# Two gated attention and mixture-of-experts layers: routing weights spread by DMA through DRAM

## The diff under test

The rows reach the partitions by DMA. `wT` has 8 unsplit rows; the SP queue stores them to a scratch tensor in DRAM and loads each row back, broadcast to 128 partitions, into a ring of four buffers. The spread matmuls, the copies from PSUM, the split of the weights and the matrix of ones are gone. `spread_first(k)` and `spread(j)` stand in the SP queue's list between the loads of the experts' weights.

```diff
+NWB = 4
...
-        wT = sb("wT", [2 * NE, B, T], F32R)
+        wT = sb("wT", [NE, B, T])
+        wscr = [nc.dram_tensor(f"wscr{k}", (NE, T), F32, kind="Internal").ap() for k in range(2 * B)]
...
+            def spread(j):
+                if NWB <= j < 2 * NE + NWB:
+                    sp.wait_ge(s["mult_done"], j - NWB + 1)
+                if j >= 2 * NE + NWB:
+                    sp.wait_ge(s["xwlo_done"], j - 2 * NE - NWB + 1)
+                sem_in, _ = spread_at(j)
+                sp.dma_start(wb[j % NWB][:, :], wscr[j // NE][j % NE:j % NE + 1, :].to_broadcast([P, T])).then_inc(sem_in, 16)
+
+            def spread_first(k):
+                sp.wait_ge(s["wT_done"], k + 1)
+                sp.dma_start(wscr[k], wT[:, k % B, :]).then_inc(s["wscr_in"], 16)
+                sp.wait_ge(s["wscr_in"], 16 * (k + 1))
+                for j in range(k * NE, k * NE + NWB):
+                    spread(j)
+
             for i in range(NE + NE + 1):
...
+                if i == NRAW + NE:
+                    spread_first(0)
+                    for j in range(NWB, NE):
+                        spread(j)
+                    spread_first(1)
                 if i >= NRAW:
                     p = i - NRAW
                     sp.wait_ge(s["conv0"] if p < NE else s["conv1"], p + 1 if p < NE else p - NE + 1)
...
+                if i >= NRAW + NE and i - NRAW < 2 * NE - NWB:
+                    spread(NWB + i - NRAW)
+            spread_first(2)
+            for j in range(2 * NE + NWB, 3 * NE):
+                spread(j)
+            spread_first(3)
+            for j in range(3 * NE + NWB, 4 * NE):
+                spread(j)
...
             def down(u):
...
-                if c == 0:
-                    pe.wait_ge(s["wb_done"], j + 1)
+                if c == 0 and j < 2:
+                    pe.wait_ge(s["vsel_read"], min(4 + 2 * j, SCH))
+                if c == 0 and j >= 2:
+                    pe.wait_ge(s["mult_done"], j - 1)
...
-                if u % CH0 == 3 and u // CH0 + 1 < 2 * NE:
-                    spread(u // CH0 + 1)
...
-                if u % CH0 == 3 and u // CH0 + 1 < 2 * NE:
-                    spread_in(u // CH0 + 1)
...
             def weigh(j):
                 dve.wait_ge(s["down_done"], CH0 * (j + 1))
-                dve.wait_ge(s["wb_done"], j + 1)
+                dve.wait_ge(*spread_at(j))
...
             def xw_make(w):
-                dve.wait_ge(s["wb1_ps"], w + 1)
-                if w >= 2:
-                    dve.wait_ge(s["gu_done"], used(w - 2))
-                dve.tensor_tensor(xw[w % 2][:, :], bank[5][:, :], xnT[:, w // NE, :], ALU.mult).then_inc(s["xw_done"], 1)
+                dve.wait_ge(*spread_at(2 * NE + w))
+                dve.tensor_tensor(wb[w % NWB][:, :], wb[w % NWB][:, :], xnT[:, w // NE, :], ALU.mult).then_inc(s["xw_done"], 1)
...
-            dve.wait_ge(s["mult_done"], 2 * NE - 1)
+            weigh(2 * NE - 1)
             xw_make(0)
-            weigh(2 * NE - 1)
```

More of the change, by code:

```diff
@@ L36 @@
 for _name, _w in (("ident", P), ("ones", P), ("heads", P), ("hmask", H), ("rank", NE), ("power", TB), ("parts", 2),
-                  ("pick", SCORES), ("vmask", SCH * VW), ("spread", NE * P)):
+                  ("pick", SCORES), ("vmask", SCH * VW)):
     AT[_name] = _n
@@ L40 @@
 NCONST = _n
-EARLY, KEPT = AT["pick"], AT["spread"]
+EARLY, KEPT = AT["pick"], NCONST
 B1 = NE * CH0
@@ L76, in constants @@
     a[0:2, AT["parts"]:AT["parts"] + 2] = [[0, -1], [1, 1]]
-    for e in range(NE):
-        for r in (e, NE + e):
-            a[r, AT["spread"] + e * P:AT["spread"] + (e + 1) * P] = 1
     return a
@@ L122, in by_pool, with build @@
     return v % 2 == 0 and v < 2 * U1 - 2
-def build(nc, const, x, ctx, attn_w, cols, rows, tail_row, router_w, b2_twice, w1, w2, gate_up_w, down_w, out):
+def build(nc, const, x, ctx, attn_w, cols, rows, tail_row, router_w, b2, w1, w2, gate_up_w, down_w, out):
     with ExitStack() as stack:
@@ L154, in build @@
         wr_sb = sb("wr_sb", [P, 2, NE])
-        b2x2 = sb("b2x2", [2 * NE, C])
+        b2_sb = sb("b2_sb", [NE, C])
         ctxT = sb("ctxT", [P, B * S])
@@ L200, in build @@
         wt = sb("wt", [P, TB, NE])
-        wsplit = sb("wsplit", [P, TB, 2, NE], F32R)
-        wT = sb("wT", [2 * NE, B, T], F32R)
-        spreadr = sb("spreadr", [2 * NE, NE * P], F32R)
+        wT = sb("wT", [NE, B, T])
+        wscr = [nc.dram_tensor(f"wscr{k}", (NE, T), F32, kind="Internal").ap() for k in range(2 * B)]
         a_in = [sb(f"a_in{i}", [P, HID]) for i in range(NRAW)]
@@ L213, in build @@
         hlo = [sb(f"hlo{i}", [P, T], F32R) for i in range(NH)]
-        wb = [sb(f"wb{i}", [P, T]) for i in range(2)]
+        wb = [sb(f"wb{i}", [P, T]) for i in range(NWB)]
         prodbuf = sb("prodbuf", [P, 2 * T])
         prod = [prodbuf[:, i * T:(i + 1) * T] for i in range(2)]
-        spread_raw = prodbuf[0:2 * NE, :]
-        xw, sg = wb, prod
+        sg = prod
         xwhi = [sb(f"xwhi{i}", [P, T], F32R) for i in range(2)]
         xwlo = [sb(f"xwlo{i}", [P, T], F32R) for i in range(2)]
-        names = """const_in const2_in const3_in x0_in x1_in ctx_in raw0_in raw1_in vec_in row_in tail_in bias_part bias_set small_in spread_set
+        names = """const_in const2_in x0_in x1_in ctx_in raw0_in raw1_in vec_in row_in tail_in bias_part bias_set small_in
             wt_ps wt_done cx_ps cx_done kv_ps kmax_done kexp_done ksm_done v_done kc_ps kvt_done m2_ps m2_done
@@ L225, in build @@
             veps_done rstd_done xn_done xnT_ps xnT_done q_ps qsub_done qexp_done mchain qsm_done qT_ps qT_done y_ps x_done
-            split_hi split_lo lg_ps rsub_done rexp_done wfirst w_done wT_ps wT_done b2_ps acc_init
-            conv0_hi conv0 up_done gelu_done hi_done lo_done down_done wb_ps wb_done mult_done accum_done
+            split_hi split_lo lg_ps rsub_done rexp_done w_done wT_ps wT_done b2_ps acc_init
+            conv0_hi conv0 up_done gelu_done hi_done lo_done down_done wscr_in mult_done accum_done
             back_ps qt_ps qt_done sc_ps sub_done p_done pt_ps pt_done pv_ps o_done oT_ps oT_done chain
-            conv1_a conv1_hi conv1 gu_done silu_done hm_done hmhi_done lo_pool lo_vector dn_done wb1_ps xw_done xwhi_done xwlo_done
+            conv1_a conv1_hi conv1 gu_done silu_done hm_done hmhi_done lo_pool lo_vector dn_done xw_done xwhi_done xwlo_done
             moe_done fin_ps ahead_done result_done out_done""".split()
@@ L232, in build, with spread_at @@
         w_in = [sem(f"w_in{i}") for i in range(NRAW)]
+        wb_in = [sem(f"wb_in{i}") for i in range(NWB)]
         def loaded(i):
             return 32 * (i // NRAW + 1)
+        def spread_at(j):
+            return wb_in[j % NWB], 16 * (j // NWB + 1)
         block = stack.enter_context(nc.Block())
@@ L276, in _ @@
                     sp.dma_start(wr_sb[:, :, :], router_w.rearrange("p (l e) -> p l e", l=2)).then_inc(s["small_in"], 16)
-                    sp.dma_start(b2x2[:, :], b2_twice).then_inc(s["small_in"], 16)
+                    sp.dma_start(b2_sb[:, :], b2).then_inc(s["small_in"], 16)
                     sp.dma_start(cst[:, EARLY:], const[:, EARLY:KEPT]).then_inc(s["const2_in"], 16)
-                    sp.dma_start(spread_raw, const[0:2 * NE, KEPT:]).then_inc(s["const3_in"], 16)
+                if i == NRAW + NE:
[3 more added lines that the diff above has]
+                    spread_first(1)
                 if i >= NRAW:
@@ L360, in low_x @@
                 pool.wait_ge(s["xwhi_done"], w + 1)
-                pool.tensor_tensor(xwlo[w % 2][:, :], xw[w % 2][:, :], xwhi[w % 2][:, :].bitcast(F32), ALU.subtract)\
+                pool.tensor_tensor(xwlo[w % 2][:, :], wb[w % NWB][:, :], xwhi[w % 2][:, :].bitcast(F32), ALU.subtract)\
                     .then_inc(s["xwlo_done"], 1)
@@ L478, in turn_w @@
                 for t in range(TB):
-                    last = turn(bank[7 if k < 2 else 6][0:2 * NE, t * P:(t + 1) * P], wsplit[:, t, :, :].bitcast(F32).rearrange("p r e -> p (r e)"))
+                    last = turn(bank[7 if k < 2 else 6][0:NE, t * P:(t + 1) * P], wt[:, t, :])
                 last.then_inc(s["wT_ps"], 1)
@@ L484, in b2_sum @@
                 pe.wait_ge(s["wT_done"], k + 1)
-                pe.matmul(bank[4][:, :], b2x2[:, :], wT[:, k, :].bitcast(F32), start=True, stop=True).then_inc(s["b2_ps"], 1)
+                pe.matmul(bank[4][:, :], b2_sb[:, :], wT[:, k, :], start=True, stop=True).then_inc(s["b2_ps"], 1)
             def back(k):
@@ L611, in up @@
                     True, True).then_inc(s["up_done"], 1)
[L613 to L621, removed]
             def down(u):
@@ L636, in _ @@
                 if u == 1:
-                    pe.wait_ge(s["spread_set"], 1)
-                    spread(0)
                     b2_sum(0)
-                if u % CH0 == 3 and u // CH0 + 1 < 2 * NE:
-                    spread(u // CH0 + 1)
                 steps(u // U0 + 1, u % U0, own)
@@ L672, in gate_up @@
                 last.then_inc(s["gu_done"], 1)
```

(22 more changed lines are left out.)

## The computation

```python
# block 0: eight experts, top 2 weights (0 for the others), weight applied to the expert's output
weights = jax.nn.softmax(masked, axis=-1)
h = jax.nn.gelu(jnp.einsum('td,edh->eth', xf, W1) + b1[:, None, :], approximate=False)
expert_out = jnp.einsum('eth,ehd->etd', h, W2) + b2[:, None, :]
out = jnp.einsum('etd,te->td', expert_out, weights)
...
# block 1: top 1, weight applied to the expert's input
w = jnp.where(top_idx == e, top_score, 0.0)[:, None]
xe = xf * w
hmid = jax.nn.silu(xe @ g) * (xe @ u)
return (acc + hmid @ d, None)
```

## The kernel as it stood

| what | before |
|---|---|
| median of 3 runs | 305.04 us (304.7 to 305.37) |
| span of the profiled execution | 301.9 us |
| TensorE (PE) busy | 266.4 us, 88% |
| VectorE (DVE) busy | 220.0 us, 73% |
| ScalarE (ACT) busy | 176.0 us, 58% |
| GpSimd (POOL) busy | 119.9 us, 40% |
| TensorE busy from 110 to 187 us | 72.2 us of 77.0 |
| VectorE busy from 110 to 187 us | 65.5 us of 77.0 |
| chain that ended last | PE 59%, DVE 26%, ACT 6% |

### One profiled run, no edit

The page is one execution under the profiler, slowest core; times in us unless marked ns, Lnnn a source line. Parts: engine busy times, 40 slices in busy tenths (PEclk is TensorE's granted clock), DMA queues, the critical chain, the costliest instruction groups (busy, mean ns, idle before and its releaser), DMA issues.

```text
span 301.9 us, 3690 instructions
## 1 busy us (share of the span) xinstructions
PE 266.4 (88%) x1145; PEld 195.1 (65%) x1145; DVE 220.0 (73%) x478; ACT 176.0 (58%) x304; POOL 119.9 (40%) x104
## 2 busy tenths in 40 slices
PE   2968679958999989989899979969799999999994
PEld 1757456726777756757678747636578776777782
DVE  3599794799689777999696798659644766575643
ACT  3327346864747587764976745723856565566552
POOL 0227570435132102554343481748134533556440
PEclk9999855997999999999999997999999999999999
DMA  7822430011000000031012010000000000010001
GB/s 218 271 69 72 140 107 15 0 53 54 0 0 0 3 0 0 0 104 54 2 53 54 0 52 0 2 0 0 2 0 2 0 0 2 0 35 2 2 0 35
DMA packets 11774, 10.60 MB, mean 35 GB/s; under 512 B 907, under 2 KB 9177, under 8 KB 11755
## 3 DMA queue, kind: packets, MB, share of 16 engines
q1 hardware_dynamic: 11586, 10.29, 11.4%
q10 hardware_dynamic: 169, 0.09, 0.1%
HBM read 9.85 MB, written 0.52 MB: 34 GB/s over the span
## 4 chain that ended last, share of the span: by engine, by line
PE 59%; DVE 26%; ACT 6%; issue 5%; POOL 2%; DMA 1%; SPq 0%; DVEq 0%; ACTq 0%
PE bank L390 14%; PE bank L392 12%; PE bank L391 12%; PE bank L386 5%; DVE hlo L1143 4%; DVE xn L937 3%; PE bank L529 3%; DVE Kb L1091 2%; PE bank L505 2%; PE bank L678 2%; PE bank L620 2%; DVE hhi L1141 2%; DVE prodbuf L1133 2%; DVE stats L926 1%; ACT hf L854 1%
## 5 line engine op out<-in xcount | busy, mean ns | idle before, releaser
L1143 DVE TENSOR_TENSOR hlo<-hf,hhi 128x512 fp32r<-128x512 f32 x64 | 54.1, 858 | 11.0 <-ACT hf L854 9.9
L854 ACT ACTIVATE hf<-bank,vcols 128x512 f32<-128x512 f32 x64 | 43.4, 691 | 10.0 <-DVE hlo L1143 8.6
L390 PE MATMUL bank<-hhi,wd_hi 128*128 128x512 f32 x100 | 42.6, 426 | 6.2 <-DVE hlo L1143 5.6
L336 POOL TENSOR_TENSOR accT<-accT,prodbuf 128x512 f32<-128x512 f32 x16 | 21.4, 1334 | 60.7 <-DVE prodbuf L1133 60.5
L1161 DVE TENSOR_TENSOR hf<-bank,prodbuf 128x512 f32<-128x512 f32 x36 | 24.8, 690 | 28.2 <-ACT prodbuf L881 28.1
L392 PE MATMUL bank<-hhi,wd_lo 128*128 128x512 f32 x100 | 39.7, 397 | 0.0
L391 PE MATMUL bank<-hlo,wd_hi 128*128 128x512 f32 x100 | 39.6, 396 | 0.0
L370 POOL TENSOR_TENSOR hlo<-hf,hhi 128x512 fp32r<-128x512 f32 x17 | 22.3, 1313 | 42.4 <-ACT hhi L887 42.4
L390 PE MATMUL bank<-xhi,wa_hi 128*128 128x512 f32 x72 | 33.9, 471 | 1.1 <-ACT hf L854 0.9
L392 PE MATMUL bank<-xhi,wa_lo 128*128 128x512 f32 x72 | 29.7, 412 | 0.0
L391 PE MATMUL bank<-xlo,wa_hi 128*128 128x512 f32 x72 | 29.6, 411 | 0.0
(11 more groups left out here) (171 smaller groups left out, 532.9 us busy)
## 6 DMA issues: line engine op xcount, KB each, us to landing
a_in<-in_gate_up_w SPq DMA_DIRECT2D x9, 256.0 KB, 2.6
a_in<-in_w SPq DMA_DIRECT2D x8, 256.0 KB, 2.9
b_in<-in_w SPq DMA_DIRECT2D x8, 256.0 KB, 3.8
b_in<-in_down_w SPq DMA_DIRECT2D x9, 128.0 KB, 2.6
cst<-in_const SPq DMA_DIRECT2D x1, 652.0 KB, 6.7
X<-in_x SPq DMA_DIRECT2D x2, 256.0 KB, 3.8
accT<-in_attn_w SPq DMA_DIRECT2D x2, 256.0 KB, 4.2
out<-X SPq DMA_DIRECT2D x4, 128.0 KB, 1.8
```

The costliest lines, as they stand in the source:

```text
L336: pool.tensor_tensor(accT[:, b, :], accT[:, b, :], prod[j % 2][:, :], ALU.add).then_inc(s["accum_done"], 1)
L390: pe.matmul(dst, w[0], x[0], start=start, stop=False, skip_group_check=True)
L854: act.activation(hf[u % NHF][:, :], bank[u % 2][:, :], ACT.Gelu, bias=bias).then_inc(s["gelu_done"], 1)
L1143: dve.tensor_tensor(hlo[u % NH][:, :], hf[u % NHF][:, :], hhi[u % NH][:, :].bitcast(F32), ALU.subtract)\
```

## Forecast, written ahead of the run

TensorE was taken to nearly set the pace once the first expert block runs, VectorE close behind. 305.0 - 11 + 12.5 + 1.5 + 3.5 + 1 = 312.5, taken as 311 us, range 304.5 to 317 us.

## Timing with the edit

The edit cost 6.8% of the run time.

The changed kernel takes 325.62 us (median of 4 runs, 323.7 to 327.14) against 304.87 us for the kernel before: 1.0684 times, 95% interval 1.0639 to 1.073, or 20.8 us slower. The profiled execution has a span of 322.8 us against 301.9 us.

What follows compares the result with a forecast made beforehand.

Steps and rivals of the forecast that it cites:

- spread matmuls and copies gone: Both blocks: 32 matmuls leave TensorE, 16 mostly off-path copies leave ScalarE; about 11 us gained, 6 first block, 5 second.
- wait for the first row, with its clock: First block: row lands near 74 us, VectorE stands some 12.5 us; TensorE's lower clock after idling adds 1 to 2 us.
- round trips at both routers of the second block: Store and load delay the first routed input: 3.5 us at the change of blocks, 1 us before the second batch.
- some savings recur: Whole kernel: some savings come again beside the waits, so the sum of 312.5 us was taken as 311 us.
- best case: First wait mostly hidden by work TensorE owed, 5 us remain, all 13 us of matmuls return: 301 us; chance of faster 0.12.

## Review

### Why the prediction had the direction but not the size

The forecast was slower, 311 us with a range from 304.5 to 317 us; the kernel took 325.6 us, and the kernel before 304.9 us. The change gains 9.4 us and pays 30 us in three places, taken away one behind the other (`xw_make` is VectorE's product of a routing weight's row and the tokens, the input of an expert of the second block; ratios are to the kernel before):

| term | forecast, us | measured, us | measured by |
|---|---|---|---|
| spread matmuls and copies gone | -11 | -9.4 | the kernel before without 30 of 32 spreads: 0.9691 |
| wait for the first row, with its clock | +12.5 and +1.5 | +14.1 | first store moved ahead of load 9: 1.0684 to 1.0221 |
| `xw_make` with both operands in SBUF | none | +9.7 | its input in PSUM: 1.0221 to 0.9903 |
| round trips at both routers of the second block | +3.5 and +1 | +6.1 | rows ready beforehand: 0.9903 to 0.9703 |
| sum | +7.5 | +20.5 | changed kernel: +20.8 |

That the costs add up follows from taking them away in a row. What stands by itself is the end of it: with all three gone the kernel takes 0.9703 times the kernel before, and the kernel before without its spreads 0.9691. The terms of 14.1 and 9.7 us are good to about 2.8 us either way, and the round trips to about 1.4 us.

**The main cause of the slowdown** is the first store's place in the SP queue: 14.1 us. The queue works in order, and the store of the first router's rows stood behind a load of weights that had to wait for the last split of the first block's weights. The rows lay ready at 45.3 us, their store was issued at 67.3 us, and VectorE stood idle from 59.2 to 73.05 us. With only this store and its four row loads moved two loads of weights ahead, the idle time was gone and the kernel took 1.0221 times the kernel before instead of 1.0684. The forecast had this wait and its size: the row was put near 74 us and was used at 73.05 us. In its parts two errors met: the store didn't wait until the load ahead of it had landed (3.2 us from the end of the last split to the issue of the row's load, where 4.4 us were forecast), and the row's load took 3.3 us where 2.6 us were forecast.

**The step that failed** is the sum, which had no term for the operands of `xw_make`. The forecast counted when its row comes and said nothing of how long the product then takes, so it stood at nothing without a reason; the runs showed 9.7 us. Before, VectorE multiplied a PSUM bank by an SBUF tile in 0.68 us each time. After, it multiplied two SBUF tiles in 0.68 to 1.77 us, 1.27 us at the median, and ended about 0.55 us behind the end of GpSimd's operation in the 13 of 16 cases in which the two met. They meet so often by the order of the work: GpSimd makes the low part of one unit (half an expert) while VectorE multiplies the gate and up branches of the next, and `xw_make` is VectorE's next operation. The product stands ahead of ScalarE's high part, GpSimd's low part and TensorE for each routed expert, and the chain of work that ended last has it with 4.7% of the span, 15 us. In a kernel with no row DMAs at all, moving this one operand from PSUM to SBUF cost 9.4 us; in the changed kernel with its first store early, moving the other one to PSUM gave back 9.7 us. The 16 products are busy 9.4 us longer by their means (1.267 for 0.681 us). The sign could be read before the run: in the kernel before, the low parts of VectorE in the first block, also an operation on two SBUF tiles, took 0.68 to 0.69 us in the 42 of 64 cases that met no operation of GpSimd and up to 1.76 us in the others (mean of all 0.858 us), while every product with a PSUM operand took 0.68 to 0.69 us.

The Trainium skill's page "SBUF — State Buffer", section "Who interferes with whom", states that a VectorE instruction with two SBUF inputs contends with a GpSimd instruction that reads SBUF, that this is an exclusive lock, and that the order of issue decides who blocks. This case's traces agree: GpSimd's operation starts first in all 13 meetings, the product ends 0.54 to 0.55 us behind it, and it runs at 0.68 us beside GpSimd when one operand is in PSUM. That it ends after 0.55 us and not after the 0.68 us that it takes alone is not explained.

**The gain** was put a little too large: 11 us, where the kernel before without 30 of its 32 spread matmuls took 9.4 us less. In the last eight experts TensorE is busy nearly all the time, and without the spreads they took 29.9 instead of 33.5 us. In the first block TensorE also waits for VectorE and GpSimd, and some of the spread matmuls stood in that time: 6.3 us of busy time less brought 4.3 us. The 16 copies of ScalarE, taken as off the path, were not tested alone.

**The round trips** of the second block, the store of a router's rows to DRAM and the load back, were put at 4.5 us and cost 6.1 us. The parts were wrong the other way round: 3.5 us were forecast at the change of blocks and 1 us before the second batch's first expert, which was taken to have slack. The runs give 1.9 us and 3.5 us. From the end of the copy of the weights to `xw_make` the changed kernel takes 4.6 us at both; with the rows ready beforehand it is 2.8 and 1.1 us, and in the kernel before it was 0.8 and 1.1 us. The 2.0 us that are left at the change of blocks are not a round trip: the change puts the last weighting of the first block ahead of the first `xw_make`, and VectorE waits there for TensorE (1.72 us). The forecast had no term for that order, and it wasn't tested alone; the kernel with all three costs gone has it too and is only 0.4 us behind the kernel before without its spreads. Near the second batch TensorE's granted clock was also at half: it had waited 2.2 us for the normalised tile, and its matmuls came 0.43 us apart from 262.9 to 269.4 us. What this clock cost was not separated.

Together: from 311 to 325.6 us are 14.6 us. Of these 9.7 are the missing term, 1.6 the gain, 1.6 the round trips, 0.1 the first wait, and 1.5 what the forecast took off its own sum of 312.5 us because "some savings recur", for which it had no row.

The forecast's best case, 301 us, assumed that most of the first wait would be hidden and all 13 us of matmuls come back. Neither happened. That the kernel with its first store early and the input of `xw_make` in PSUM takes 301.0 us is the same number on another way: its wait is removed, and it still pays its round trips.

### What to carry to other kernels

When data moves from PSUM to SBUF, count the operands of every VectorE operation that reads it, and look in the trace at what GpSimd does beside it: here a product of two SBUF tiles stood still while GpSimd worked on SBUF tiles, and one PSUM operand freed it. When a DMA is put into the list of an engine that works in order, follow the waits of everything ahead of it; a store whose data is ready belongs ahead of loads that wait for buffers. Replacing matmuls by a trip through DRAM paid here only where the trip could start early: the first block could hide it, but both routers of the second block needed their rows at once. A change of order that comes along with a change of means (here the last weighting ahead of the first routed input) deserves a term of its own.

### What the runs showed that was not expected

- The product of two SBUF tiles ended 0.54 to 0.55 us behind GpSimd's operation in each of the 13 meetings, so one operation can cost 1.77 us instead of 0.68. Moving one operand of 16 such operations of 0.68 us changed the kernel's time by 3%.
- Row loads of 256 KB, all partitions from one 2 KB row of DRAM, landed in 3.3 us in the median (3.0 to 4.2), against 2.6 us for the 256 KB loads of weights. They did not slow VectorE's product when it had one PSUM operand: with one to three loads under way it took 0.67 to 0.69 us.
